# In the even steps of the last two layers the next input is turned ahead of the feature products instead of behind them

### What does this kernel compute?

```python
for l in range(L):                      # L = 2
    m_left  = einsum('bsh,oh->bso', h, W_left[l])
    m_right = einsum('bsh,oh->bso', h, W_right[l])
    u_left  = einsum('bih,bjh->bij', h, m_left) / temper
    u_right = einsum('bih,bjh->bij', h, m_right) / temper
    u = u_left * adj_tri + u_left * diag_mask + u_right * swapaxes(adj_tri, 1, 2)
    delta = exp(u) * adj
    attention = delta / (sum(delta, axis=2) + 1e-10)
    h_lin = einsum('bsh,oh->bso', h, W_lin[l]) + b_lin[l]
    h = relu(layer_norm(attention @ h_lin, ln_a[l], ln_b[l]))
x = layernorm(x + h)
```

### What was edited?

In the steps with even s, the three transposes of the own input (item 0) are issued ahead of the feature products, right behind the linear product. Before, they were issued behind the last chunk of the feature products and ahead of the contexts. Odd steps keep their order. Only TensorE's program is touched. An own input exists from step 8 to step 15, so four groups move: those of steps 8, 10, 12 and 14.

```diff
                     if s % 2 == 0 and item(3) is not None:
                         lin(item(3))
+                    if s % 2 == 0 and own_input(s, item) is not None:
+                        transpose_x(item(0))
                     if batch is not None:
                         features(batch, m, (1, 2) if (batch, m) == (2 * RUN, 1) else range(C - 1) if ended else range(C))
                     if ended:
                         transpose_deltas(first)
                     if batch is not None and ended:
                         features(batch, m, (C - 1,))
-                    if own_input(s, item) is not None:
+                    if s % 2 and own_input(s, item) is not None:
                         transpose_x(item(0))
                     if s % 2 and item(3) is not None:
                         lin(item(3))
                     if ended:
                         contexts(first)
```

### What did one profiled run look like?

One profiled execution on the slowest core, in us unless ns is written; L12 is line 12 of the kernel. 1 busy time (PEld: TensorE's weight loads), 2 busy tenths in 40 slices (PEclk: granted clock), 3 DMA queues, 4 the chain that ended last, 5 costly groups with the idle time before them and its releaser, 6 DMA issues.

```text
span 367.6 us, 9655 instructions; the slowest of 8 cores (363.3 to 367.6 us)
## 1 busy us (share of the span) xinstructions
PE 350.1 (95%) x3430; PEld 315.4 (86%) x3430; DVE 267.7 (73%) x687; ACT 216.9 (59%) x462; POOL 191.3 (52%) x350
## 2 busy tenths in 40 slices
PE   7799999999999999999999999999999999999970
PEld 4796889989899989999999999998898989898850
DVE  2457779899899768888877778545655766455896
ACT  3554676856665464655466766586556474554465
POOL 7044463555767544444445567776735534444561
PEclk9699999999999999999999999999999999999995
DMA  7791522220301113123131211252123000000022
GB/s 187 180 258 59 114 71 70 72 70 4 117 5 21 68 38 92 28 48 92 28 92 27 78 40 28 67 139 46 58 80 79 9 10 16 16 2 14 23 83 86
DMA packets 21120, 24.07 MB, mean 65 GB/s; under 512 B 11344, under 2 KB 18000, under 8 KB 21072
## 3 DMA queue, kind: packets, MB, share of 16 engines
q1 hardware_dynamic: 21072, 23.44, 23.2%
HBM read 18.62 MB, written 1.57 MB: 55 GB/s over the span
## 4 chain that ended last, share of the span: by engine, by line
PE 85%; issue 4%; DVE 4%; DMA 2%; ACT 2%; POOL 1%; SPq 0%; DVEq 0%; POOLq 0%; ACTq 0%
PE bank L548 61%; PE bank L582 4%; PE bank L765 4%; PE bank L748 4%; PE bank L621 3%; PE bank L720 3%; PE bank L839 2%; DMA w_raw<-in_weights 2%; PE bank L633 1%; PE bank L867 1%; PE bank L781 1%; POOL attn_work L1848 1%; PE bank L848 0%; ACT m_kept L1128 0%; PE bank L604 0%
## 5 line engine op out<-in xcount | busy, mean ns | idle before, releaser
L548 PE MATMUL bank<-w_hi,xt_hi 128*128 128x384 f32 x240 | 87.5, 364 | 1.9 <-DVE w_lo L1263 1.7
L548 PE MATMUL bank<-xt_hi,w_hi 128*128 128x256 f32 x288 | 82.9, 288 | 0.5 <-ACT m_kept L1128 0.5
L548 PE MATMUL bank<-w_hi,xt_lo 128*128 128x384 f32 x240 | 81.5, 339 | 0.0
L548 PE MATMUL bank<-w_lo,xt_hi 128*128 128x384 f32 x240 | 81.3, 339 | 0.0
L548 PE MATMUL bank<-xt_lo,w_hi 128*128 128x256 f32 x288 | 80.0, 278 | 0.0
L548 PE MATMUL bank<-xt_hi,w_lo 128*128 128x256 f32 x288 | 79.9, 277 | 0.0
L548 PEld LDWEIGHTS bank<-xt_hi,w_hi 128*128 128x128 f32 x288 | 54.1, 188 | 4.8 <-issue 4.4
L1848 POOL TENSOR_TENSOR attn_work<-attn_work,vec 128x384 f32<-128x384 f32 x32 | 33.1, 1054 | 44.8 <-ACT attn_work L974 44.8
L548 PEld LDWEIGHTS bank<-xt_hi,w_lo 128*128 128x128 f32 x288 | 54.3, 189 | 0.0
L548 PEld LDWEIGHTS bank<-xt_lo,w_hi 128*128 128x128 f32 x288 | 54.2, 188 | 0.0
L548 PEld LDWEIGHTS bank<-w_hi,xt_hi 128*128 128x128 f32 x240 | 45.7, 191 | 6.4 <-DVE w_lo L1263 2.5
(11 more groups left out here) (175 smaller groups left out, 744.1 us busy)
## 6 DMA issues: line engine op xcount, KB each, us to landing
w_raw<-in_weights SPq DMA_DIRECT2D x18, 576.0 KB, 4.0
v_in<-v_kept_tile SPq DMA_DIRECT2D x64, 49.5 KB, 2.0
vec<-in_vectors SPq DMA_DIRECT2D x6, 288.0 KB, 4.4
normed<-in_x SPq DMA_DIRECT2D x8, 192.0 KB, 5.4
edges<-in_adj SPq DMA_DIRECT2D x48, 32.0 KB, 1.7
out<-normed SPq DMA_DIRECT2D x8, 192.0 KB, 1.9
vec<-in_vectors SPq DMA_DIRECT2D x2, 480.0 KB, 5.8
vec<-in_vectors SPq DMA_DIRECT2D x4, 192.0 KB, 5.1
```

Source lines behind the costliest of these rows:

```text
L548: last = nc.tensor.matmul(outp, l(c), r(c), start=(c == 0 and k == 0), stop=(c == C - 1 and k == 2))
```

### How long did it take before?

| | |
|---|---|
| median of 3 runs | 368.63 us (368.3 to 368.92) |
| the profiled execution | 369.34 us, span of its slowest core 367.6 us |
| spans of the eight cores | 363.3 to 367.6 us, granted clock 0.979 to 0.990 |
| TensorE matmul busy | 350.1 us (95%) |
| TensorE weight load busy | 315.4 us (86%) |
| VectorE / ScalarE / GpSimd busy | 267.7 / 216.9 / 191.3 us |
| chain that ended last | TensorE 85% of the span, the split products (L548) alone 61% |

### Faster or slower?

Change in run time: +0.38%.

The changed kernel took 369.57 us (median of 17 runs), the kernel before 368.02 us in the runs beside it (17 runs; its 368.63 us further up were three of them). The ratio is 1.0038, 95% interval 1.0023 to 1.0052: slower by about 1.4 us (0.8 to 1.9). Where a run was disturbed, with the cores of a die at a lower clock (one of the changed kernel's 17, at 385.07 us), the ratio leaves it out.

What follows compares the result with a forecast made beforehand. TensorE was taken to set the pace, by what it executes plus what it waits for. Four moved groups at 0.30 less 0.02 us add 1.1 us, 368.63 to 369.7 us, range 368.8 to 370.3.

Steps and rivals of the forecast that it cites:

- taking the transposes out of the old place returns only 0.02 us: Between last feature matmul and next step's first: 1.34 us with transposes, 1.32 us without, since ScalarE's copy must be awaited.
- in the new place they cost about 0.30 us: Between linear product and first feature chunk nothing waits, so each three-transpose group costs full time, estimated between 0.24 and 0.42 us.
- four times 0.28 us, 1.1 us in all: Groups of steps 8, 10, 12 and 14: 4 x (0.30 - 0.02) = 1.1 us more for the kernel.
- the kernel takes 369.7 us: Whole kernel: from 368.63 to 369.7 us; chance 0.67 of slower by over 0.2%, 0.27 of within 0.2%.
- the waits that move ahead with the transposes have slack: At the moved transposes in even steps: their waits hold nothing up, as the turned input is read two steps later.
- the time could fall if ScalarE got to its copy sooner: Ahead of the right product: 0.3 us moves at no cost, less crowding on ScalarE, 368.3 us; faster by over 0.2%: 0.06.
- cutting a run of split products is what costs: Follow-up rival: breaking the run between linear and feature products costs 0.3 us per double step, not the wait; no chance given.
- the earlier contexts cost something: Follow-up rival: leaving the place behind the last chunk costs 0.2 us or more per double step, 0.8 in all; no chance given.

### Why was the prediction right?

The main cause, shown: the three transposes had stood in time that TensorE spends waiting for ScalarE's copy of the left product (m_kept): the code lets the right product, which shares a PSUM bank with the left one, begin only behind that copy. Moved ahead of the feature products they cost 0.28 us each time, and the wait that they had filled stood idle again, 0.23 or 0.24 us in each of the four places. Steps 8 to 15, the four pairs of steps in which the change acts, grew from 50.37 to 51.58 us (mean of the eight cores), +1.2 us of the measured +1.4 us. With that wait closed by another order of the right product's chunks, the same order of the transposes took 366.65 us, 0.9977 of the kernel before (0.9955 to 1.0000), and the whole loss was gone, and 0.7 us more, since two such waits outside the changed steps were closed with it. With the same closing in the old place it took 1.0002 of before (0.9985 to 1.0020). A double step (an even and an odd step together) took 12.54 us with the transposes in the new place and 12.59 us in the old one, so without the wait the new place is not the dearer one.

- That taking the transposes out of the old place returns only 0.02 us, because the right product has to wait for the copy either way: the mechanism held. From the last feature matmul to the right product it is 1.34 us with the transposes, 1.32 us without, and 1.32 us with them behind the contexts. In whole double steps the old place costs 12.59 us with transposes against 12.54 us without, 0.05 us.
- That in the new place they cost about 0.30 us, an estimate between 0.24 and 0.42 us: near, with the wait closed, 12.54 with them against 12.26 us without, 0.28 us. The same pair with the wait open is 12.82 against 12.54 us.
- That this makes four times 0.28 us, 1.1 us in all: the measured loss is 1.4 us (0.8 to 1.9). The sum left a term out. Four times 0.23 us (0.28 less the 0.05 returned) is 0.9 us, and that is what one core lost in steps 8 to 15 (50.37 to 51.28 us). On the others most double steps with a wait, 25 of 32 over all cores, are 0.10 us longer still: the matmuls behind the wait keep a slower pace (below). The kernel before already had it in steps 6 and 7, where some cores took 12.64 instead of 12.54 us.
- That the kernel takes 369.7 us: that the measured 369.57 us lies so near is partly luck. The forecast set out from 368.63 us, the median of the first three runs, and the kernel before took 368.02 us over 17; that start was 0.6 us too high and the forecast loss 0.3 us too small, and the two errors partly cancel.
- That the waits that move ahead with the transposes have slack: held, no wait is shown in front of a transpose of the input, before or after.
- That the time could fall if ScalarE got to its copy sooner and its turned copies stood less crowded behind it: neither came. The copy starts 0.36 us behind the start of the last feature matmul, 0.37 us before. ScalarE's own order was not changed, and its copy to xt_hi still starts right behind, 0.71 us after that of m_kept, 0.70 us before (step 10).

Two rivals were tried. That cutting a run of split products is what costs fell, because the transposes cost as much at a point where the run is broken anyway (ratio 1.0038, 1.0022 to 1.0055). That the earlier contexts cost something fell, because with the contexts early and the transposes behind them the kernel took 1.0007 of before (0.9987 to 1.0027).

### What carries over to other kernels?

Work in front of a wait that ends at a fixed distance from an earlier instruction can be nearly free: here three transposes that cost 0.28 us elsewhere cost 0.05 us there. Before moving such work, look for the same place without it, where the profile shows the bare wait. A wait in a full stream can also go by reordering: here the wait guarded one bank of two, and making the chunks outside that bank first removed it. A stage's gain still has to reach the end: closing the two waits that the kernel before had shortened its last stage by 0.7 us and brought nothing measurable (ratio 1.0002); in the last step TensorE then waited 0.5 us longer for VectorE.

### What did the runs show of the hardware?

A wait of TensorE shown as 0.23 or 0.24 us cost 0.28 us of a double step (12.54 to 12.26 us when it was closed).

A stream of equal weight loads and matmuls showed two paces. The split feature products start every 0.1176 us or every 0.113 us, in the same kernel and at the same granted clock of 1.00, and stay with one pace until the stream is interrupted. The left features right behind the linear product go at the slow pace in the kernel before (step 10, core 7: 304.43 to 306.43, 17 gaps of 0.1176 us); behind transposes they go at the fast one. Over 16 gaps that is about 0.06 us, enough for the 0.05 us by which the new place is the cheaper one once the wait is closed. Behind the wait for m_kept the pace is slow on some cores and fast on others. Changed kernel, core 7, end of step 11 (10 gaps in 1.17 us):

```profile
309.14 0.28 PE L548 MATMUL bank<-xt_lo,w_hi 128*128 128x256 f32 x1
...
310.31 0.28 PE L548 MATMUL bank<-xt_hi,w_lo 128*128 128x256 f32 x1
```

and core 5 (12 gaps in 1.36 us):

```profile
307.86 0.28 PE L548 MATMUL bank<-xt_hi,w_lo 128*128 128x256 f32 x1
...
309.22 0.28 PE L548 MATMUL bank<-xt_hi,w_lo 128*128 128x256 f32 x1
```

Over the whole right product it makes the 0.10 us: from its first matmul to what follows it is 3.26 us on core 7 and 3.16 us on core 5. What picks the pace stays open; no run isolated it.

VectorE's mask of the last step, a product of two SBUF tensors, took 1.28 us where GpSimd's product began at the same time, and 0.42 us where VectorE began 0.08 us ahead. On five of the eight cores GpSimd began 0.47 us ahead, and the mask took 1.12 us. The kernel before, core 6, VectorE and then GpSimd:

```profile
352.37 1.28 DVE L1653 TENSOR_TENSOR graph_work<-graph_work,edges 128x256 f32<-128x256 f32 x1
```

```profile
352.37 1.00 POOL L1935 TENSOR_TENSOR graph_work<-graph_work,vec 128x384 f32<-128x384 f32 x1
```

and core 7 of the same execution:

```profile
354.52 0.42 DVE L1653 TENSOR_TENSOR graph_work<-graph_work,edges 128x256 f32<-128x256 f32 x1
```

```profile
354.60 1.21 POOL L1935 TENSOR_TENSOR graph_work<-graph_work,vec 128x384 f32<-128x384 f32 x1
```

In the first case TensorE waits 0.96 us for the mask in front of its last transposes (L848), in the second not at all. The Trainium skill, "SBUF — State Buffer", section "Who interferes with whom", has it that a VectorE instruction with two SBUF inputs and a GpSimd instruction that reads SBUF exclude each other, and that the one issued first goes first. The rows agree for VectorE: its product is longer by 0.86 us where both start together, and by 0.70 us where GpSimd is ahead. For GpSimd they are no clean sign: it took 1.21 us where VectorE was 0.08 us ahead and 1.00 us where both began together, but 1.31 us where it was itself ahead. How long the held one stands exactly, no run isolated.
